# Identity products on TensorE behind each maximum in the attention core's long runs of maxima

### What is the reference?

```python
def attention(x):                                # phases 1 and 3; h = 16 heads
    scores = einsum('bhqd,bhkd->bhqk', q, k)     # causal; phase 1 adds slope_h * (j - i)
    w = softmax(scores / sqrt(16), axis=-1)      # exp(s - max of the row) / sum
    return einsum('bhqk,bhkd->bqhd', w, v).reshape(b, s, e) @ Wo + bo
x = x + attention_a(layernorm(x)); x = x + experts(layernorm(x))
x = x + attention_b(layernorm(x)); x = x + experts(layernorm(x))
```

### Which lines change?

`with_fills` goes through the finished plan and collects runs: maxima, with turns and outputs of sums among them, between two entries of scores, sums or projections. In a run of six and more maxima it puts a `fill` behind each maximum but the last: 98 for each attention phase. A `fill` on TensorE is two products of the identity with itself (float32, 128 rows, 128 and 64 columns) into the bank pair of the next scores, which overwrite them; before the first one for that pair it waits for the exponential that last read it. The other engines pass over these entries.

```diff
+FILL_COLS = (P, P // 2)
+FILL_RUN = 6
...
+def with_fills(plan):
+
+    filled, run, scored = [], [], 0
+
+    def close(run):
+        fills = sum(item[0] == "max" for item in run) >= FILL_RUN
+        for n, item in enumerate(run):
+            filled.append(item)
+            if fills and item[0] == "max" and any(later[0] == "max" for later in run[n + 1:]):
+                filled.append(("fill", scored))
+
+    for item in plan:
+        if item[0] in ("max", "turn", "ctx", "out"):
+            run.append(item)
+            continue
+        close(run)
+        run = []
+        filled.append(item)
+        scored += item[0] == "qk"
+    close(run)
+    return filled
...
 def build(nc, A, parts="afbf"):
-    plan = core_plan()
+    plan = with_fills(core_plan())
...
-                begun = set()
+                begun, begun_fills = set(), set()
...
+                    elif item[0] == "fill":
+                        sq = layer * SQ + item[1]
+                        if sq >= 2 and sq not in begun_fills:
+                            pe.wait_ge(exp_done, sq - 1)
+                        begun_fills.add(sq)
+                        for n in FILL_COLS:
+                            pe.matmul(exp_banks[sq % 2][:, 0, 0:n], ident[:, :], ident[:, 0:n], start=True, stop=True)
```

### What did one profiled run look like?

The page is one execution under the profiler, slowest core; times in us unless marked ns, Lnnn a source line. Parts: engine busy times, 40 slices in busy tenths (PEclk is TensorE's granted clock), DMA queues, the critical chain, the costliest instruction groups (busy, mean ns, idle before and its releaser), DMA issues.

```text
span 2047.6 us, 36352 instructions
## 1 busy us (share of the span) xinstructions
PE 1711.6 (84%) x12410; PEld 1059.9 (52%) x12410; DVE 1439.7 (70%) x3081; ACT 1109.5 (54%) x1975; POOL 680.1 (33%) x764
## 2 busy tenths in 40 slices
PE   6799999999877777888688999999998777779820
PEld 5445454445655666774244454544446556667710
DVE  5688989885767733885446889898757667348843
ACT  2254757667555656663123457575664556656610
POOL 6000101001366355445650001010013663644466
PEclk9687989889988899998885789898898889999965
DMA  7530304000444455665753103030004545556644
GB/s 233 165 60 2 63 4 62 4 2 7 180 168 147 149 161 166 195 195 186 216 187 52 21 2 63 2 63 1 2 7 180 173 145 160 167 161 200 197 151 118
DMA packets 127906, 225.96 MB, mean 110 GB/s; under 512 B 15364, under 2 KB 91028, under 8 KB 123444
## 3 DMA queue, kind: packets, MB, share of 16 engines
q1 hardware_dynamic: 103152, 156.49, 25.3%
q0 software_dynamic: 24576, 67.14, 12.0%
HBM read 124.20 MB, written 98.84 MB: 109 GB/s over the span
## 4 chain that ended last, share of the span: by engine, by line
PE 62%; DVE 11%; issue 8%; DMA 6%; ACT 6%; POOL 3%; another core or an unknown queue 2%; SPq 1%; ACTq 0%; DVEq 0%; POOLq 0%
PE late_banks L1659 14%; PE late_banks L1617 11%; PE late_banks L1449 9%; PE exp_banks L1645 8%; PE exp_banks L1466 7%; POOL ring_t L1043 3%; DVE chunk_max_t L2076 2%; PE late_banks L1424 2%; PE late_banks L1623 2%; PE late_banks L1482 2%; DVE inter_t L1957 2%; ACT probs_t L1287 2%; DMA ring_t<-expert_rows,rows_of_t 2%; PE late_banks L1535 2%
## 5 line engine op out<-in xcount | busy, mean ns | idle before, releaser
L1287 ACT ACTIVATE probs_t<-exp_banks 128x1024 f32<-128x1024 f32 (+3 forms) x640 | 538.9, 896 | 323.4 <-PE exp_banks L1645 320.8
L2076 DVE TENSOR_REDUCE chunk_max_t<-late_banks 128x1 f32<-128x512 f32 (+1 forms) x960 | 601.9, 683 | 102.7 <-PE late_banks L1617 86.1
L1125 POOL TENSOR_SCALAR_AFFINE_SELECT probs_t<-probs_t 128x512 f32<-128x512 f32 x128 | 81.2, 635 | 807.7 <-ACT probs_t L1287 807.7
L1449 PE MATMUL late_banks<-tokensT_t,fetched_t 128*128 x2048 | 309.7, 298 | 34.5 <-ACT fetched_t L1191 25.3
L1659 PE MATMUL late_banks<-probs_t,values_t 128*32 128x512 f32 (+3 forms) x2560 | 319.6, 574 | 1.9 <-POOL probs_t L1125 1.1
L1038 POOL DMA_INDIRECT ring_t<-token_rows,index_t x256 | 248.6, 971 | 207.4 <-PE late_banks L1424 137.9
L1957 DVE TENSOR_TENSOR inter_t<-late_banks,silu_t 64x256 f32<-64x256 f32 x512 | 217.7, 425 | 136.8 <-ACT silu_t L1208 94.8
L1043 POOL DMA_INDIRECT ring_t<-expert_rows,rows_of_t x256 | 244.2, 954 | 202.4 <-DVE x_sb_t L1975 139.3
L1449 PEld LDWEIGHTS late_banks<-tokensT_t,fetched_t 128*128 128x128 f32 x2048 | 264.3, 202 | 66.8 <-issue 49.2
L1466 PE MATMUL exp_banks<-fetched_t,inter_t 64*128 64x128 f32 x2048 | 193.8, 310 | 76.6 <-DVE inter_t L1957 45.8
L1617 PE MATMUL late_banks<-contextT_t,Qp_t 50*128 50x512 f32 (+7 forms) x640 | 235.0, 512 | 7.9 <-DVE values_t L2045 2.1
(11 more groups left out here) (225 smaller groups left out, 1897.6 us busy)
## 6 DMA issues: line engine op xcount, KB each, us to landing
expert_rows<-outs_t SPq DMA_DIRECT2D x256, 256.0 KB
weights_t<-in_experts SPq DMA_DIRECT2D x8, 1728.0 KB, 13.8
Qp_t<-q_rows SPq DMA_DIRECT2D x12, 768.0 KB
weights_t<-in_experts SPq DMA_DIRECT2D x4, 2112.0 KB, 7.3
q_rows<-part_hi_t SPq DMA_DIRECT2D x16, 512.0 KB, 6.3
k_rows<-part_hi_t SPq DMA_DIRECT2D x16, 512.0 KB, 6.3
Kp_t<-k_rows SPq DMA_DIRECT2D x8, 768.0 KB
q_rows<-part_lo_t SPq DMA_DIRECT2D x16, 256.0 KB, 6.5
```

The lines of the kernel that those rows point to most:

```text
L1287: act.activation(probs[:, e % NP, 2 * p:2 * p + 2, off:QB], exp_banks[sq % 2][:, :, off:QB], ACT.Exp, scale=D ** -0.5).then_inc(exp_done, 1)
L1449: last = pe.matmul(bank[:, blk * P:(blk + 1) * P], fetched[:, n % NFETCH, blk, k * P:(k + 1) * P], tokensT[:, bass.ds(starts_of[n][blk] + ...
L2076: op = dve.tensor_reduce(chunk_max[:, b, p, chunk_row(r), chunk_col(b, r, c)], bank[:, 0:n].rearrange("q (p k) -> q p k", p=len(parts)), A ...
```

### How long did it take before?

| | |
|---|---|
| median of 3 runs | 2056.9 us (2049.74 to 2060.03) |
| profiled execution | 2051.99 us, span 2047.6 us |
| mean granted TensorE clock | 0.878 |
| busy: PE, PEld, DVE, ACT, POOL | 1711.6, 1059.9, 1439.7, 1109.5, 680.1 us |
| chain that ended last, by engine | PE 62%, DVE 11%, issue 8%, DMA 6%, ACT 6%, POOL 3% |

### What was predicted before the run?

VectorE was taken to bound the runs of maxima, TensorE at half clock the scores and sums after them. 28 us gained less 10 paid made 18 us less, about 2038 us, with 2016 to 2066 holding 8 times in 10.

### What happened to the run time?

New time over old: 1.0674, so slower.

The change makes the kernel slower: 2204.68 us (median of 10 runs) against 2057.72 us, a ratio of 1.0674 (95% interval 1.0632 to 1.0717), 147 us more. The profiled execution took 2236.29 us (span 2232.5 us), some 32 us above the median, so its stretches overstate the loss a little; they are read for where it lies.

A forecast was written before the change was run, and what follows sets the result against it.

The forecast's parts named there:

- TensorE is busy nearly throughout, VectorE paces the runs, and low clock outlives them: In the core: VectorE busy 2.00 of 2.00 us within runs, clock down to 0.50, sums afterwards 1.86 us instead of 1.00.
- A product and its pair fit about into VectorE's time: In runs of maxima at full clock: runs grow little, 0.05 us charged a pair, 10 us in all.
- The pairs bring the clock: In 119 us at half clock outside runs: about half of a possible 55 us comes back, 28 us gained.
- The strongest way to slower: In the runs: clock falls anyway, about 0.2 us a pair unhidden, 40 us added, 2097 us; slower had 0.18.

### Why was the prediction wrong?

The forecast was 2038 us, faster; measured were 2204.68 against 2057.72 us, a ratio of 1.0674 (1.0632 to 1.0717).

**Main cause.** The added identity products span all 128 rows of TensorE's array. Products for maxima lie in one half of 64 rows and alternate between the halves, so in the kernel before one overlaps the next, and VectorE sets the pace at 0.61 us a maximum even at half clock. A full-height pair forces turns: at half clock 1.04 us for the pair, then 0.72 us for the product alone, 1.76 us; at full clock 0.59 + 0.43 = 1.02 us. In the profiled execution 263 of the pairs' 784 recorded products ran at full clock, a third. By estimate from these steps 66 pairs x 0.41 and 130 x 1.15 make 177 us; the two cores grew by 87 and 93 us. With all 196 pairs at full clock the same estimate is 80 us, so the half clock made the turns dearer but isn't all of the loss.

With the rows changed, 64 instead of 128 (and with them the bank written), the kernel with the same pairs took 2057.92 us against 2052.72, ratio 1.0002 (0.9963 to 1.0042): the loss was gone. In a run at half clock five maxima then took 3.33 us, 0.67 each, instead of 1.76. With the products left out and their wait kept, the ratio was 0.9997.

Over 64 rows the trace has an identity product and a product for maxima start together, at 100.82 us; over 128 rows none do. The Trainium skill, "TensorE: Matmul & The Clock Gate", Part 3 (packing small matmuls), states that a weight load overlaps running products "only when row_grp differs", that is, when it goes to other groups of rows. Between a pair over 128 rows and a product the trace agrees: the pair's first load starts at 84.92 us, as the product before ends (84.99), and the next product's load at 85.96, as the pair ends (86.03). Over 64 rows the trace has more overlap than that: a pair's load starts at 100.39 us, beside the product on its own half that is recorded from 100.22 to 101.01 us, though ends are modelled.

Step by step:

- *TensorE is busy nearly throughout, VectorE paces the runs, and low clock outlives them.* This held; it is what made the runs look like free room on TensorE.
- *A product and its pair fit about into VectorE's time, so 0.05 us a pair, 10 us in all.* This step failed, and it decided the outcome. The pair was sized by its 192 columns, 0.375 us at full and 0.70 at half clock; the trace shows 0.59 and 1.04, and weight loads that are busy 4.00 of 6.00 us in such a run. And the product beside it was taken as still overlapped: in turns even 0.375 and the product's 0.43 us make 0.8, over VectorE's 0.61. With the same pair in bfloat16, which takes 0.26 us at half clock, the kernel still took 73 us more, because at half clock the product alone takes 0.72 us; only at full clock, with 0.19 + 0.43 = 0.62 us, did pair and product fit.
- *The pairs bring the clock: 28 us gained.* This failed twice. The clock didn't come: TensorE was busy 12.00 of 12.00 us at a granted 0.50, and time at half clock in the cores, 2 x (1 - granted clock) x length, rose from 242 to 376 us in the profiled execution. And where it did come, it paid nothing that could be measured: with one bfloat16 product of 512 columns over 64 rows for each pair, time at half clock fell to 161 us, and the ratio was 1.0022 (0.999 to 1.0055). The regained clock lay mostly on maxima, of whose 1280 recorded products 166 instead of 287 started at half clock; of the 2560 for sums it was 184 instead of 204. In that kernel's first run VectorE was the limit, busy 5.96 of 6.00 us, and the clock fell again before the run ended (0.89 from 68 to 70 us, 0.50 from 70 to 72), with TensorE's wait of 3.07 us for the maxima's way back still to come; the sums behind it took 1.86 us. Holding the clock for most of the time with one float32 product of 512 columns over 128 rows (means of 0.96 and 0.90 in the cores) cost 1.06 us a piece, and the time was 8.3% longer.
- *The strongest way to slower: the clock falls all the same, and 0.2 us of each pair isn't hidden, 2097 us.* The direction came, given a chance of 0.18, and so did the half clock in a full stream. But this sum too left the product overlapped: the 0.2 us was 1.15 at half clock and 0.41 at full.

What stays open is why the clock stayed at 1.00 in some runs with pairs (154 to 166 us) and lay at 0.50 in others (204 to 216 us), with TensorE busy throughout in both. Identity products in the wait between a run and its first scores were not tried.

### What carries over to other kernels?

An engine with little work of its own in a stretch isn't free there: before filling it, look at which rows of the array its products use, and keep a filler on the half that the next product leaves alone. Price a product by its records and weight loads in the trace, not by its columns alone, and at both clocks. And ask of clock regained where it lies: inside a stretch that another engine paces it is worth nothing, so count how much of the work that the clock does limit ran at the low clock.

### What did the runs show of the hardware that was not expected?

- TensorE busy without a gap doesn't by itself mean full clock: with the float32 pairs, 12.00 of 12.00 us busy at a granted 0.50; with single float32 products of 512 columns in their place, 30.00 of 30.00 us at 1.00 in one run and at a mean of 0.53 in the first.
- At half clock a full-height pair between two half-height products cost more than its own time: in bfloat16 it added 0.38 us to a maximum while it took 0.26 us itself. At full clock it took 0.19 us, and a maximum 0.62 instead of 0.61 us.
- 784 recorded float32 products over 64 rows, in runs where TensorE shows busy 8.00 of 8.00 us, cost no time that could be measured (ratio 1.0002).
